# A transformer layer on eight cores: partition maxima by TensorE transpose, biases added in PSUM, more store buffers, weight passes spread anew

## What was changed

- Spreading a column of partition maxima: TensorE transposes the column, broadcast along the free axis, into a 128-column piece of PSUM bank 7, and VectorE reduces it there. The memory row, its buffers and GpSimd's part are gone. Bank 7 is reserved for this after job 7, and the V, Q and K projections use seven banks.
- V and Q biases are added in place in PSUM, and the f32 staging tiles (`V32`, `Q32`) are gone. V stores have 4 buffers instead of 2, Q and K stores 5 instead of 2, and ternary pieces 4 instead of 2; a store is issued one job later.
- Raw V weights have four load slots per block instead of two. The pieces that are loaded early only for their maximum (`PRE`) come as halves in two buffers, and begin at job 0 of the first block.
- Weight passes: the first 30 pieces of the absolute sum of `w_fc` are taken in the V projection (blocks 1 to 3), 50 in Q/K jobs 0 to 39; the 80 ternary pieces of `w_fc` in jobs 44 to 127, together with 50 pieces of the sum of `w_proj`; the last 30 of those in S and P of the first group. The ternary pieces of `w_proj` now run from job 3 of the first O through the second S to job 30 of the first F. The load ring of these passes in the Q/K stage has 3 buffers instead of 4.

The core of the diff:

```diff
-RA, RB, PA, VV = 176128, 184320, 192512, 200704
-V32 = [200704, 202752]
-VST = [204800, 206848]
+RA, RB, PA, PB, VV = 176128, 184320, 192512, 131072, 200704
+VST = [200704, 202752, 204800, 206848]
...
+TR = [155648 + 4096 * i for i in range(3)]
+TQ8 = [167936 + 1024 * i for i in range(4)]
+QST = [200704, 202752, 206848, 172032, 174080]
...
     def bank_of(n):
-        return n % 8 if n < J0 else (n - J0) % 6
+        if n < 8:
+            return n
+        return (n - 8) % 7 if n < J0 else (n - J0) % 6
+
+    before = {}
+    last = {}
+    for _m in range(NTOT):
+        before[_m] = last.get(bank_of(_m))
+        last[bank_of(_m)] = _m
 
     def bank_wait(e, n):
-        if n < J0:
-            if n >= 8:
-                s, v = ev_of(n - 8)
-                e.wait_ge(sm[s], v)
-        elif n < J0 + 6:
-            for m in range(184, 192):
-                if bank_of(m) == n - J0:
-                    s, v = ev_of(m)
-                    e.wait_ge(sm[s], v)
-        else:
-            s, v = ev_of(n - 6)
+        if before[n] is not None:
+            s, v = ev_of(before[n])
             e.wait_ge(sm[s], v)
+
+    def ar_cols(slot):
+        return pb[7][:, slot * 128:(slot + 1) * 128]
...
+    for _t in range(4, 16):
+        PRE[(0, _t - 4)] = _t
...
-            if r >= 4:
-                e.wait_ge(sm["vw_v"], 4 * (r - 1))
-            e.dma_start(out=wraw_v(r), in_=wv[r * 128:(r + 1) * 128, :]).then_inc(sm["l_w%d" % (r % 2)], 16)
+            if r % 4 < 2:
+                e.wait_ge(sm["vw_v"], 4 * (r - 3))
+            e.dma_start(out=wraw_v(r), in_=wv[r * 128:(r + 1) * 128, :]).then_inc(sm["l_w%d" % (r % 4)], 16)
...
+                    for h in range(2):
+                        m = 2 * (t - 4) + h
+                        if m >= 2:
+                            e.wait_ge(sm["ppd"], m - 1)
+                        e.dma_start(out=bf(PA + 4096 * h, 1024), in_=pre_src(t, h)).then_inc(sm["l_p%d" % h], 16)
...
-        def spread(idx, c, slot):
-            row = ard[idx - 1:idx, :]
-            e.dma_start(out=row.rearrange("a (q o) -> (a q) o", o=1), in_=col(c)).then_inc(sm["ar_w"], 16)
-            e.wait_ge(sm["ar_w"], 16 * idx)
-            e.dma_start(out=arb[:, slot * 128:(slot + 1) * 128],
-                        in_=row.broadcast_to([128, 128])).then_inc(sm["ar"], 16)
-            e.wait_ge(sm["ar"], 16 * idx)
...
+        for k in range(NVU):
+            if k % 10 == 0:
+                e.wait_ge(sm["vw_v"], 16 * (k // 10 + 2) if k < 20 else 64)
+            if k >= 2:
+                e.wait_ge(sm["t_a"], k - 1)
+            e.dma_start(out=bf(PB + 4096 * (k % 2), 1024), in_=fc_src(k)).then_inc(sm["vl%d" % (k % 2)], 16)
...
+    NVU = 30
+    TSTEP = [[] for _ in range(128)]
+    for _k in range(NVU, 80):
+        TSTEP[(_k - NVU) * 40 // 50].append(("a", _k))
+    for _k in range(80):
+        TSTEP[44 + _k * 84 // 80].append(("q", _k))
+    for _k in range(50):
+        TSTEP[46 + _k * 82 // 50].append(("b", _k))
...
+    for _k in range(50, 80):
+        _j = (_k - 50) * 32 // 30
+        USTEP[(("S", 0) if _j < 16 else ("P", 0), _j % 16)].append(("b", _k))
...
+                if ob > 0 and j < 10:
+                    k = (ob - 1) * 10 + j
+                    e.wait_ge(sm["vl%d" % (k % 2)], 16 * (k // 2 + 1))
+                    t_abs(bf(PB + 4096 * (k % 2), 1024), k)
...
-                if i < 2:
-                    e.wait_ge(sm["v_2"], 64)
-                    e.wait_ge(sm["ws0"], 16 * 32)
-                    e.wait_ge(sm["ws1"], 16 * 32)
-                if i >= 2:
-                    e.wait_ge(sm["qs%d" % (i % 2)], 16 * (i // 2))
+                if i < 3:
+                    e.wait_ge(sm["ws%d" % (i if i < 2 else 3)], 16 * 16)
+                if i >= 5:
+                    e.wait_ge(sm["qs%d" % (i % 5)], 16 * (i // 5))
+                bk = pb[bank_of(n)]
                 if oc < 16:
-                    if i >= 2:
-                        e.wait_ge(sm["q_2"], i - 1)
-                    e.activation(bf(Q32[i % 2], 512), pb[bank_of(n)], AF.Identity,
-                                 bias=bu[:, oc:oc + 1]).then_inc(sm["q_e"], 1)
+                    e.activation(bk, bk, AF.Identity, bias=bu[:, oc:oc + 1]).then_inc(sm["q_e"], 1)
                     e.wait_ge(sm["q_e"], i + 1)
-                    e.activation(bh(QST[i % 2], 1024)[:, 0:512], bf(Q32[i % 2], 512), AF.Copy,
+                    e.activation(bh(QST[i % 5], 1024)[:, 0:512], bk, AF.Copy,
                                  scale=R64).then_inc(sm["q_1"], 1)
...
-                if i >= 1:
-                    store(n - 1)
-                if i % 8 == 4:
+                if i >= 2:
+                    store(n - 2)
...
         def gather(idx, c, slot, op):
-            e.wait_ge(sm["ar"], 16 * idx)
-            ch(e.tensor_reduce(col(c), arb[:, slot * 128:(slot + 1) * 128], axis=AX.X, op=op))
+            e.wait_ge(sm["ar"], idx)
+            e.tensor_reduce(col(c), ar_cols(slot), axis=AX.X, op=op).then_inc(sm["ar_d"], 1)
+            got[0] += 1
+            e.wait_ge(sm["ar_d"], got[0])
...
-                e.wait_ge(sm["v_1"], n - 1)
-                e.wait_ge(sm["v_2"], n - 1)
-            e.scalar_tensor_tensor(bf(V32[n % 2], 512), bf(BVR, 512), col(UV + ob), pb[bank_of(n)],
+            e.scalar_tensor_tensor(bk, bf(BVR, 512), col(UV + ob), bk,
                                    op0=AL.mult, op1=AL.add).then_inc(sm["v_e"], 1)
             e.wait_ge(sm["v_1"], n + 1)
             e.wait_ge(sm["v_e"], n + 1)
-            e.tensor_tensor(quad(VST[n % 2])[:, :, 1, :],
-                            bf(V32[n % 2], 512).rearrange("p (t k) -> p t k", t=4),
-                            quad(VST[n % 2])[:, :, 0, :], op=AL.subtract).then_inc(sm["v_2"], 1)
+            e.tensor_tensor(quad(VST[n % 4])[:, :, 1, :],
+                            bk.rearrange("p (t k) -> p t k", t=4),
+                            quad(VST[n % 4])[:, :, 0, :], op=AL.subtract).then_inc(sm["v_2"], 1)
...
+                if ob == 0 and j == 13:
+                    gather(3, GXV, 0, AL.max)
+                    gather(3, GXV + 1, 1, AL.max)
+                if ob == 1 and j == 13:
+                    gather(4, GXV + 2, 2, AL.max)
...
-                if i % 8 == 1:
+                if i % 8 == 3:
...
-                if i % 8 == 3:
-                    gather(ar_o(t), WOG + t, t % 2, AL.max)
+                if i % 8 == 5:
+                    gather(ar_idx(("O", t)), WOG + t, t % 2, AL.max)
...
+        def spread(cols, slot, done):
+            if done:
+                e.wait_ge(sm["ar_d"], done)
+            for q, c in enumerate(cols):
+                mm = e.matmul(ar_cols(slot + q), col(c).broadcast_to([128, 128]), idn, start=q == 0,
+                              stop=q == len(cols) - 1, is_transpose=True)
+            mm.then_inc(sm["ar"], 1)
+
+        e.wait_ge(sm["rdy_w"], 1)
+        spread([MXW, MXB], 0, 0)
+        e.wait_ge(sm["rdy_w"], 2)
+        spread([MXX], 2, 2)
...
+                i = oc * 4 + sb
+                if i % 8 == 4:
+                    e.wait_ge(sm["o_m"], i // 8 + 1)
+                    spread([WOM + i // 8], (i // 8) % 2, ar_idx(("O", i // 8)) + 1)
```

More of the change, by code:

```diff
@@ L51 @@
 WOR, WOP = 147456, 131072
[L52 to L55, removed]
+TR = [155648 + 4096 * i for i in range(3)]
+TQ8 = [167936 + 1024 * i for i in range(4)]
+QST = [200704, 202752, 206848, 172032, 174080]
+TCA = 204800
 RE, RY, SLOT, RH, TMP = 0, 32768, 65536, 98304, 180224
@@ L194, in build_core @@
     PRE = {}
[L195 to L211, removed]
@@ new lines, in build_core, with pre_src @@
+    for _t in range(16, 28):
+        PRE[(1, _t - 16)] = _t
+    for _t in range(28, 40):
+        PRE[(2, _t - 28)] = _t
+    for _t in range(40, 48):
+        PRE[(3, _t - 40)] = _t
+    def pre_src(t, h):
+        c = h * 1024
+        if t < 16:
+            return wv[t * 128:(t + 1) * 128, c:c + 1024]
+        return wqk[(t - 16) * 128:(t - 15) * 128, c:c + 1024]
+    NVU = 30
+    TSTEP = [[] for _ in range(128)]
+    for _k in range(NVU, 80):
+        TSTEP[(_k - NVU) * 40 // 50].append(("a", _k))
@@ new lines, in build_core @@
+    for _k in range(80):
+        TSTEP[44 + _k * 84 // 80].append(("q", _k))
+    for _k in range(50):
+        TSTEP[46 + _k * 82 // 50].append(("b", _k))
+    TLIST = [u for row in TSTEP for u in row]
+    TBASE = [sum(len(row) for row in TSTEP[:i]) for i in range(129)]
+    NA = [sum(1 for u in TLIST[:i] if u[0] != "q") for i in range(len(TLIST) + 1)]
+    USTEP = {}
+    for _j in range(16):
+        USTEP[(("S", 0), _j)] = []
+        USTEP[(("P", 0), _j)] = []
+        USTEP[(("O", 0), _j)] = [("q", _j - 3)] if _j >= 3 else []
+        USTEP[(("S", 1), _j)] = [("q", 13 + _j * 20 // 16 + _i) for _i in range((_j + 1) * 20 // 16 - _j * 20 // 16)]
@@ new lines, in build_core @@
+    for _j in range(40):
+        USTEP[(("F", 0), _j)] = [("q", 33 + _j * 47 // 31 + _i)
```

(190 more changed lines are left out.)

160 lines of the change are left out of this document (54 added, 106 removed), and 6 rows, old and new, of the table SEMS.

## The program it belongs to

```python
# x: (8, 2048, 2048); one layer, then one output of the same shape
qkv = einsum('bsh,oh->bso', x, w_qkv) + b_qkv
q, k, v = split(qkv, 3, axis=-1)
probs = softmax(einsum('bqh,bkh->bqk', q, k) / sqrt(2048))
attn = einsum('bsh,oh->bso', einsum('bqk,bkh->bqh', probs, v), w_out) + b_out
x = layernorm(x + attn)

def ternarize_weight(w):            # mean over the whole matrix
    abs_mean = maximum(mean(abs(w)), 1e-5)
    thr = 0.7 * abs_mean
    return where(w > thr, 1, where(w < -thr, -1, 0)) * abs_mean
h = square(relu(einsum('bsd,hd->bsh', x, ternarize_weight(w_fc))))      # 5120 wide
x = layernorm(x + einsum('bsh,dh->bsd', h, ternarize_weight(w_proj)))
```

## Baseline

| | before |
|---|---|
| median of 3 runs | 5834.46 us |
| lowest and highest of them | 5618.33 and 6376.74 us |
| the profiled execution's own time | 5631.14 us |
| its span on the slowest core (core 6) | 5629.6 us |
| spans of the 8 cores | 5542.0 to 5629.6 us |
| TensorE busy | 5083.6 us (90%) in 22592 matmuls |
| VectorE, ScalarE, GpSimd busy | 1754.7, 1063.5, 725.9 us |
| HBM read, written | 619.28 MB, 104.87 MB |

### Profiler output for the unedited kernel

One profiled execution on the slowest core, in us unless ns is written; L12 is line 12 of the kernel. 1 busy time (PEld: TensorE's weight loads), 2 busy tenths in 40 slices (PEclk: granted clock), 3 DMA queues, 4 the chain that ended last, 5 costly groups with the idle time before them and its releaser, 6 DMA issues.

```text
span 5629.6 us, 59856 instructions; the slowest of 8 cores (5542.0 to 5629.6 us)
## 1 busy us (share of the span) xinstructions
PE 5083.6 (90%) x22592; PEld 2257.3 (40%) x22592; DVE 1754.7 (31%) x2151; ACT 1063.5 (19%) x1560; POOL 725.9 (13%) x874
## 2 busy tenths in 40 slices
PE   1879789876889589999999999999999999989997
PEld 0334333322333234444444444444444444434443
DVE  5534322155522135564102133101233210332102
ACT  1202044411133302222100113100123100121100
POOL 0000011122211112521010201011111011020011
PEclk9888897878888789999999999999999999999998
DMA  6355667666777667852114631112741111531111
GB/s 168 96 142 168 161 168 189 190 188 184 197 207 203 164 237 240 267 171 63 49 38 157 194 111 38 48 38 78 230 158 38 41 47 46 173 116 42 46 38 44
DMA packets 234110, 728.08 MB, mean 129 GB/s; under 512 B 23504, under 2 KB 89040, under 8 KB 189280
## 3 DMA queue, kind: packets, MB, share of 16 engines
q1 hardware_dynamic: 90144, 449.91, 25.4%
q0 software_dynamic: 57664, 207.21, 14.3%
q10 hardware_dynamic: 86016, 67.13, 3.8%
HBM read 619.28 MB, written 104.87 MB: 129 GB/s over the span
## 4 chain that ended last, share of the span: by engine, by line
PE 67%; DMA 24%; DVE 5%; issue 3%; ACT 1%; POOL 0%; ACTq 0%; DVEq 0%; SPq 0%; POOLq 0%
PE pb L1145 31%; PE pb L1146 31%; DMA ard<-st 5%; DMA kd<-ah 4%; DMA qd<-ah 3%; DMA arb<-ard 3%; DMA qfc<-a 3%; DMA af<-wqk 2%; DMA af<-wv 2%; PE pb L1095 2%; PE pb L1097 2%; DVE st L816 1%; DVE a L894 1%; DMA af<-wpr 1%; DMA ah<-vd 1%
## 5 line engine op out<-in xcount | busy, mean ns | idle before, releaser
L1145 PE MATMUL pb<-ah,a 128*128 128x512 f16 x5120 | 1942.2, 379 | 11.3 <-DVE ah L963 9.7
L1146 PE MATMUL pb<-ah,a 128*128 128x512 f16 x5120 | 1942.1, 379 | 0.0
L1145 PE MATMUL pb<-ah,ah 128*128 128x512 f16 x3072 | 1173.2, 382 | 72.5 <-DMA ah<-kd 58.6
L1146 PE MATMUL pb<-ah,ah 128*128 128x512 f16 x3072 | 1172.9, 382 | 0.0
L1114 PE MATMUL pb<-ah,ah 128*128 128x512 f16 x2048 | 860.5, 420 | 227.8 <-DVE ah L830 227.8
L1116 PE MATMUL pb<-ah,ah 128*128 128x512 f16 x2048 | 859.2, 420 | 0.0
L1145 PEld LDWEIGHTS pb<-ah,a 128*128 128x128 fp8e4 x5120 | 501.3, 98 | 619.1 <-issue 17.2
L1146 PEld LDWEIGHTS pb<-ah,a 128*128 128x128 fp8e4 x5120 | 501.3, 98 | 605.7 <-issue 3.9
L1095 PE MATMUL pb<-ah,ah 128*128 128x512 f16 x1024 | 408.9, 399 | 189.9 <-DVE ah L755 120.6
L1145 PEld LDWEIGHTS pb<-ah,ah 128*128 128x128 f16 x3072 | 302.3, 98 | 444.3 <-issue 94.2
L1146 PEld LDWEIGHTS pb<-ah,ah 128*128 128x128 f16 x3072 | 302.3, 98 | 368.6 <-issue 18.3
(11 more groups left out here) (137 smaller groups left out, 2977.1 us busy)
## 6 DMA issues: line engine op xcount, KB each, us to landing
af<-wfc POOLq DMA_DIRECT2D x160, 512.0 KB, 6.7
af<-wpr POOLq DMA_DIRECT2D x160, 512.0 KB, 6.3
af<-wqk SPq DMA_DIRECT2D x64, 1024.0 KB, 7.5
ah<-kd SPq DMA_DIRECT2D x64, 1024.0 KB, 5.6
ah<-vd SPq DMA_DIRECT2D x64, 1024.0 KB, 5.5
ah<-wod SPq DMA_DIRECT2D x64, 1024.0 KB, 5.5
a<-qfc SPq DMA_DIRECT2D x160, 256.0 KB, 2.7
a<-qpr SPq DMA_DIRECT2D x64, 640.0 KB, 3.9
```

The costliest lines, as they stand in the source:

```text
L1145: e.matmul(bk, stat(k, m, c, 0), moving(k, c, 0), start=c == 0, stop=False)
L1146: mm = e.matmul(bk, stat(k, m, c, 1), moving(k, c, 1), start=False, stop=c == nchunk - 1)
```

## Expected

The prediction took the kernel as bound by TensorE, which waits in the first 1965 us that the change touches. Its terms were 5631 - 40 - 105 - 270 + 20 = 5236, say 5240 us, with a range of 5140 to 5470.

## Timing with the edit

Change in run time: -7.6%.

The kernel is faster: the ratio of the new time to the old is 0.924, with a 95% interval of 0.916 to 0.932. The profiled execution took 5198.06 us, beside 5631.14 before, with a span of 5196.2 us on core 0 beside 5629.6 on core 6.

What follows compares the result with a forecast made beforehand.

Steps and rivals of the forecast that it cites:

- the two causes named for Q/K: Q and K projection: VectorE stands behind the round trips and ScalarE behind the two store buffers; with both gone, -270 us.
- The main cause: Q and K projection: round trips hold VectorE; their removal, together with that of the store-buffer waits, closes TensorE's gaps, -270 us.
- The mechanism given: Q and K projection: TensorE waits 227.8 us for VectorE to finish converted weights, and VectorE stands behind the round trips.
- ScalarE behind the two store buffers: Q and K projection: ScalarE is held by two store buffers, named beside the round trips within the -270 us.
- Q/K, predicted -270 us: Q and K projection: 4096 matmuls are 888 us, the stage took 1230 and should take 960, -270 us.
- the DMA limit that was put into it: Q and K projection: DMA becomes the next limit, about 200 MB left at a share near 0.8 in 960 us.
- The lower clock goes with the gaps: Q and K projection: the clock of 0.79 to 0.84 should mostly rise once TensorE's gaps close.
- V, predicted -105 us: V projection: four load buffers for two, and half loads in two buffers, remove most waits, about -105 us.
- V had 614 us, from 120.6 to 735: V projection: 2048 matmuls need 444 us at 217 ns each, but had 614 us from 120.6 to 735 us.
- The head, predicted -40 us: Before the first matmul: transposes leave some 5 us of each of two round trips, one of 27 us, about -40 us.
- The moved passes: First score and feed-forward stages: passes moved out of Q/K find room in ScalarE and VectorE; +20 us allowed.
- The way to the other side: TensorE's queue stops for output-weight maxima and seven-bank evictions; if VectorE lags, Q/K stays 1230, total 5650 us; slower 0.02.

## Looking back

### Why the prediction was right, and where it was not

The prediction was 5240 us in a range of 5140 to 5470, from -40 us in the head, -105 in V, -270 in Q/K and +20 later. The undisturbed time is 5198 us and the kernel is faster, so the direction and the range hold. That the total is nearer than its terms is in part luck: one edge between V and Q/K was misplaced, which made V's term too large and that of Q/K too small, and of the two causes named for Q/K only one counted. The steps one by one:

- **The main cause is the one that carried the sum: the round trips are gone from Q/K.** With all maxima and sums written to memory and read back again, and all else as in the changed kernel, Q/K took 1166.2 us instead of 932.9; that is 233 of the 313 us that the change took out of Q/K. The mechanism given was VectorE standing behind the round trips, and so late with the converted weights. It is only one part. With the 16 output-weight round trips copied in GpSimd's queue and read by nobody, Q/K was 1121.5 us although VectorE waited for none; with the transfers alone in SyncE's queue it was 1035.6 us; with VectorE waiting for those it was 1130.7 us. A round trip also keeps GpSimd from issuing the loads of the weight passes, or slows those loads (11.6 us to landing against 6.6), and then ScalarE and VectorE run late on the passes, and TensorE waits for what VectorE makes. How the 233 us divide between these ways is open.
- **"ScalarE behind the two store buffers" was wrong as a cause.** The prediction named it beside the round trips as what holds Q/K. Before, ScalarE waited 642 us for Q and K stores in this stage. With two store buffers put back alone Q/K took 951.8 us, 19 us more; put back beside the round trips they cost 26 us more. ScalarE was busy 135.48 of 305.20 us in the first stretch of Q/K after the change, so it had time to wait.
- **Q/K, predicted -270 us, measured -313.** The term was off by the DMA limit that was put into it: a share near 0.8 was expected to hold the stage at 960 us. The share is 0.64 to 0.78 at 200 to 235 GB/s and TensorE is busy 895 of 905 us. Even with the 60 moved weight passes put back into Q/K, at a share of 0.83 to 0.87 and about 255 GB/s, the stage took 969.6 us.
- **"The lower clock goes with the gaps" is shown for one level only.** The clock in Q/K did rise, from 0.79 to 0.84 before to 0.98 to 0.99. Two lower levels lay behind the old figure. In the kernel before, on core 3, after 11.4 us of waiting for converted weights the first eight matmuls ran at a granted clock of 0.50 (1.2 GHz) for 3 us, and those behind them at 1.00; that level went with the gaps. The other is 0.81, in stretches of 20 us without a gap in them. Before, cores 0, 1, 6 and 7 had 20 to 21 of these in Q/K, cores 4 and 5 five or six, cores 2 and 3 none, and the waits do not tell them apart (core 3 waited 244.8 us for converted weights, core 6 227.8). After, they are all but gone from Q/K. What they cost there is not shown: Q/K took 1230.0 and 1195.7 us on cores 2 and 3, but as long on cores 4 and 5 (1249.2 and 1259.1) as on cores 0 and 1 (1248.7 and 1252.2).
- **V, predicted -105 us, measured -80.** The step that was off is that V had 614 us, from 120.6 to 735: 735 us was the edge of a window. The first Q/K matmul before came at 709.6 us on core 6, the last 41.8 us of that being a wait for the first converted Q/K weights, so there was less to gain; V and Q/K together were predicted at -375 us and measured at -392. And 30 passes moved into V cost there: with all passes put back into Q/K, V took 483.4 us instead of 511.9, though some 12 of these 28 us are stretches at a clock of 0.81 in this one execution (an estimate: with two store buffers and the same V stage, almost without such stretches, V took 500.2 us). In the waits three stops for converted V weights at the block changes are left, 36.0 us on core 0. The prediction gave V's gain to the load buffers alone; with the round trips put back V took 535.5 us, so 24 us or more of the gain are theirs, and the rest, some 56 us, was not taken apart.
- **The head, predicted -40 us, measured -36.5**: right. Two round trips, of 27.7 and 21.6 us, are off the chain of waits, and the load of x, 25.3 us, has come onto it.
- **The moved passes, predicted +20 us in the later stages, measured -1**: with the 60 passes put back the Q/K stage was 37 us longer, V 28 and the rest 6 us shorter, and the span 5171.7 us beside 5169.4. Spreading the passes anew is worth next to nothing here, some 14 us if the 0.81 stretches in V are allowed for.
- **The way to the other side**, TensorE's own queue stopping for each maximum when VectorE lags, exists but is small here: 10.0 us in 7 stops on core 0. Where the loads of the passes came late, with the copy that nobody reads in GpSimd's queue, it was 163.3 us in 14 stops.

What is left open: the biases in PSUM, the seven banks and the four buffers of the ternary pieces were not tried alone. With round trips and two store buffers both put back, Q/K was 1192.2 us beside 1245.6 before, or 1212.9 on the two cores of before that had no 0.81 stretch, so some 20 to 53 us are left for everything else.

### What to carry to other kernels

A tiny transfer that several queues wait for costs also where nobody waits for its value: 17 round trips in this stage, each a write of 0.5 KB and a read of 64 KB, cost 233 us, and 16 of them with no reader still cost 189. The ways are the engine that waits for the value, the loads that stand behind it in the issuing queue, and the transfers beside it. Look for periodic holes in the rate line of DMA, and do a reduction over partitions on an engine that has the data, if its result is on the way of an engine that works in order. A long wait is no cause until its engine is short of time: behind 642 us of ScalarE waiting for stores lay a gain of 19 to 26 us.

### What the runs showed of the hardware that was not expected

A write of one 4-byte value from each of 128 partitions, 0.5 KB in all, took 15.8 us to landing in the median of 25 in the kernel before, longer than a load of 1 MB of raw Q/K weights (7.5 us in the median of 64). The Trainium skill, "DMA: Bandwidth & Descriptors", states under "Rules for kernel authors" that a strided or non-contiguous last dimension becomes one descriptor per element. A column with one value in each partition is close to that case, but no run here shows it: the trace counts packets, and the first such write of the kernel with all maxima through memory went in 32 packets.

TensorE has stretches at a clock of 0.81 in which it is never idle, 78 matmuls in 20 us instead of 94 or 95. The changed kernel has one in V, on core 0 (stretch, length, TensorE busy and count, clock, DMA share, GB/s):

```profile
440.00:460.00 20.00, 20.00 (x94) 1.00 0.70 210
460.00:480.00 20.00, 13.62 (x51) 0.83 0.47 162
480.00:500.00 20.00, 20.00 (x78) 0.81 0.74 206
...
580.00:600.00 20.00, 20.00 (x78) 0.81 0.09 27
```

Cores 0 to 5 had six such full stretches each in V, which took 509.2 to 531.9 us on them; cores 6 and 7 had none, and it took 494.7 and 494.0. The level came and went by pairs of cores (0 and 1, 2 and 3, 4 and 5, 6 and 7) in both kernels, and what sets it is open. It is neither 1.2 nor 2.4 GHz. The Trainium skill, "TensorE: Matmul & The Clock Gate", Part 1, names a peak-current limiter that takes a whole die to 13/16 of the clock under dense matmuls on several of its cores, which is this figure; it also says to budget that rate for matmuls on all cores, and there the profiled execution differs: with eight cores at work the clock was 0.99 to 1.00 on every core from 1900 us to 5140 us, and pairs, not dies, fell to 0.81.
